# Many-head cross attention over 1601 keys: another timetable of preparation and result units, a lead of 16 bundles instead of 18, and idle transposes in fill and drain

**Trace summary.** One profiled execution on the slowest core, in us unless ns is written; L12 is line 12 of the kernel. 1 busy time (PEld: TensorE's weight loads), 2 busy tenths in 40 slices (PEclk: granted clock), 3 DMA queues, 4 the chain that ended last, 5 costly groups with the idle time before them and its releaser, 6 DMA issues. The chain is left out here.

```text
span 2902.1 us, 74278 instructions
## 1 busy us (share of the span) xinstructions
PE 2535.6 (87%) x31022; PEld 1708.5 (59%) x31022; DVE 1931.2 (67%) x6301; ACT 1407.3 (48%) x2596; POOL 435.2 (15%) x304
## 2 busy tenths in 40 slices
PE   7998854798999999999999999999969998988544
PEld 5776643455777556666666666666645555665423
DVE  5554413576311478888888888888588885556776
ACT  3442311465334345555555555555469953334521
POOL 1000022342000100000000000000008930753200
PEclk9998876899899989999999999999789999999866
DMA  7970231000000100000000100000012211990000
GB/s 238 332 271 11 81 93 32 8 3 18 8 22 15 43 25 25 31 31 25 25 25 25 36 25 25 25 25 14 2 41 94 89 37 65 355 353 19 2 0 15
DMA packets 73374, 189.52 MB, mean 65 GB/s; under 512 B 12130, under 2 KB 39717, under 8 KB 73008
## 3 DMA queue, kind: packets, MB, share of 16 engines
q1 hardware_dynamic: 64912, 156.68, 16.4%
q10 hardware_dynamic: 7104, 26.23, 2.5%
q0 software_dynamic: 1024, 1.85, 0.2%
HBM read 154.19 MB, written 30.79 MB: 64 GB/s over the span
## 5 line engine op out<-in xcount | busy, mean ns | idle before, releaser
L3174 DVE CUSTOM_DVE_ANT_0 L_xattn_junk<-L_xattn_ps_mx,L_xattn_shift 128x512 f32<-128x512 f32 (+1 forms) x1024 | 544.7, 569 | 140.0 <-issue 139.0
L3245 ACT ACTIVATE L_xattn_pT<-L_xattn_ps_st 128x512 f32<-128x512 f32 x768 | 417.1, 595 | 352.2 <-PE L_xattn_ps_st L3002 231.1
L3017 PE MATMUL L_xattn_ps_mx<-L_xattn_kT,L_xattn_qb 32*128 32x512 f32 (+1 forms) x2048 | 513.9, 554 | 1.2 <-DVE L_xattn_tops L3174 1.2
L3002 PE MATMUL L_xattn_ps_st<-L_xattn_qb,L_xattn_kT 32*128 32x256 f32 (+1 forms) x3328 | 471.4, 383 | 0.0
L3212 DVE TENSOR_TENSOR L_xattn_pT<-L_xattn_pT,L_xattn_capT 128x1024 f32<-128x1024 f32 (+1 forms) x325 | 362.1, 1115 | 18.3 <-ACT L_xattn_pT L3245 15.9
L3002 PEld LDWEIGHTS L_xattn_ps_st<-L_xattn_qb,L_xattn_kT 32*128 32x128 f32 (+1 forms) x3328 | 340.9, 185 | 7.0
L3067 PE MATMUL L_xattn_ps_pv<-L_xattn_pT,L_xattn_v 128*17 128x128 f32 x6656 | 266.9, 280 | 0.0
L3067 PEld LDWEIGHTS L_xattn_ps_pv<-L_xattn_pT,L_xattn_v 128*17 128x17 f32 x6656 | 150.8, 98 | 144.4 <-issue 114.4
L3017 PEld LDWEIGHTS L_xattn_ps_mx<-L_xattn_kT,L_xattn_qb 32*128 32x128 f32 x2048 | 169.3, 185 | 32.0 <-DVE L_xattn_tops L3174 27.1
L3029 PE MATMUL L_xattn_ps_st<-L_xattn_less,L_xattn_ones_b 3*128 3x512 bf16 x768 | 187.6, 390 | 0.5 <-ACT L_xattn_pT L3245 0.5
L2940 POOL TENSOR_TENSOR L_xattn_qb<-ln_sq,L_xattn_four 128x256 f32<-128x256 f32 x32 | 20.6, 645 | 993.8 <-PE L_xattn_ps_st L3002 989.1
(11 more groups left out here) (626 smaller groups left out, 4941.7 us busy)
## 6 DMA issues: line engine op xcount, KB each, us to landing
L_xattn_ctxT<-context_turned SPq DMA_DIRECT2D x64, 800.5 KB, 6.8
context_turned<-L_xattn_ctxT SPq DMA_DIRECT2D x32, 800.5 KB, 9.4
L_xattn_ctx<-in_ctx SPq DMA_DIRECT2D x32, 768.0 KB
L_xattn_ctx<-in_ctx ACTq DMA_DIRECT2D x32, 768.0 KB
L_attn_cc<-scratch_rows SPq DMA_DIRECT2D x32, 512.0 KB, 3.7
L_xattn_out_keys<-scratch_q SPq DMA_DIRECT2D x32, 200.1 KB, 10.0
L_ffn_w<-in_L_ffn_w SPq DMA_DIRECT2D x4, 1024.0 KB, 10.5
L_ffn_w<-in_L_ffn_W SPq DMA_DIRECT2D x16, 256.0 KB, 3.1
```

The costliest lines, as they stand in the source:

```text
L3002: last = nc.tensor.matmul(st[0:chunk[j], w % 3, 256 * c2:256 * c2 + 256], kT[n % 3][r:r + 32, P * j:P * j + chunk[j]], qb[n % 3][r:r + 32, ...
L3017: last = nc.tensor.matmul(mx[:, w % 3, to:to + width], qb[n % 3][32 * g:32 * g + 32, 2 * (p % 2):2 * (p % 2) + 2, :].rearrange("p h q -> p ...
L3174: last = nc.vector.tensor_tensor_reduce(out=junk[:, w % 3, to:to + width], in0=mx[:, w % 3, to:to + width], in1=shift[:, k0:k0 + width], s ...
L3245: nc.scalar.activation(pT[b % HELD][:, :, gi, :], st[:, w % 3, :].rearrange("p (c k) -> p c k", c=2), ACT.Exp)\
```

**Timings so far.**

| what | before |
|---|---|
| median of 3 runs | 2907.46 us (2895.34 to 2909.18) |
| the profiled execution: its own time, its span | 2903.92 us, 2902.1 us |
| mean granted TensorE clock | 0.921 |
| PE busy, DVE busy, ACT busy | 2535.6, 1931.2, 1407.3 us |
| first and last masked maximum of the stage | 990.6 and 2051.1 us |

**Computes.**

```python
def _L2_xattn_ref(query, key, value, mask, W_q, W_k, W_v, W_o):
    ...                                  # _split: [B, S, 128] -> [B, 16, S, 8]
    Q = _split(query @ W_q.T)
    K = _split(key @ W_k.T)
    V = _split(value @ W_v.T)
    scores = jnp.einsum('bhqd,bhkd->bhqk', Q, K) / jnp.sqrt(jnp.float32(D_K))
    scores = jnp.where(mask, -jnp.inf, scores)
    attn_w = jax.nn.softmax(scores, axis=-1)
    attn_w = jnp.nan_to_num(attn_w, nan=0.0)
    out = jnp.einsum('bhqk,bhkd->bhqd', attn_w, V)
    ...                                  # heads merged
    return merged @ W_o.T
...
x = x + _L2_xattn_ref(_layernorm(x, axis=-1), ctx_1024, ctx_1024, mask_1x1xSxS2_bk1, L2_xattn_W_q, ...)
```

**Change tried.**

`LEAD` goes from 18 to 16. `PREPARED` becomes a table by batch, counted from the batch's first bundle, that holds the values of batch 0 too; the units of the result come from `FINISHED`, and those of the last batch from `LAST_FINISHED`. The turning of the cap moves from bundle -12 to -9, the bundles masked by TensorE from 1, 4, 8, 11 to 0, 4, 7, 11. `kept_busy` puts two transposes into each bundle of the fill that has no unit, and three into each bundle of the drain. VectorE caps probabilities after the work of E1 and E3 in a bundle instead of before it. In `ln_tensor` eight transposes of the identity are left out in this stage at i = 2.

```diff
@@ ln_tensor
-        if i < 3:
+        if i < 3 and not (between and i == 2):
             for _ in range(8):
                 nc.tensor.transpose(tp[i % 2][:, 0:P], c.ident[:, :], c.ident[:, :])
@@ many_head_cross_attention
-    LEAD = 18
+    LEAD = 16
-    FIRST, LAST = -LEAD, ROUND * (B - 1) + ROUND + 10
+    FIRST, LAST = -LEAD, ROUND * B + 8
-    AHEAD = -LEAD - ROUND
-    PREPARED = {0: ("K", 0), 2: ("V", 0), 4: ("K", 1), 6: ("V", 1), 9: ("K", 2), 11: ("V", 2), 13: ("K", 3), 17: ("V", 3)}
-    FIRST_VALUES = {-17: 0, -15: 1, -13: 2, -11: 3}
-    CAP_TURNED = -12
-    ON_TENSOR = (1, 4, 8, 11)
+    PREPARED = {-20: ("K", 0), -18: ("K", 1), -15: ("K", 2), -13: ("V", 0), -12: ("K", 3), -11: ("V", 1), -8: ("V", 2), -3: ("V", 3)}
+    FINISHED = {-2: "M", 19: "E1", 21: "E2", 23: "E3"}
+    LAST_FINISHED = {-2: "M", 18: "E1", 19: "E2", 20: "E3"}
+    CAP_TURNED = -9
+    ON_TENSOR = (0, 4, 7, 11)
...
         def early(b):
-            for n in range(1, B):
-                i = b - ROUND * n - AHEAD
-                if i in PREPARED:
-                    kind, m = PREPARED[i]
+            for n in range(B):
+                kind, m = PREPARED.get(b - ROUND * n, (None, 0))
+                if kind == "V" or kind == "K" and n:
                     return kind, n, m
-            return ("V", 0, FIRST_VALUES[b]) if b in FIRST_VALUES else None
+            return None
         def late(b):
-            for kind, at in (("M", -3), ("E1", 18), ("E2", 20), ("E3", 22)):
-                n, off = divmod(b - at, ROUND)
-                if off == 0 and 0 <= n < B:
+            for n in range(B):
+                kind = (FINISHED if n < B - 1 else LAST_FINISHED).get(b - ROUND * n)
+                if kind:
                     return kind, n, 0
             return None
...
+            def kept_busy(b):
+                if b < 0 and not early(b) and not late(b) and b != CAP_TURNED:
+                    for _ in range(2):
+                        nc.tensor.transpose(st[:, 2, 0:P], c.ident[:, :], c.ident[:, :])
+                elif BUNDLES - LEAD < b < BUNDLES:
+                    if b == BUNDLES - LEAD + 1:
+                        pe.wait_ge(topped, 2 * BUNDLES)
+                    for _ in range(3):
+                        nc.tensor.transpose(mx[:, 0, 0:P], c.ident[:, :], c.ident[:, :])
...
                 prepare(early(b))
                 prepare(late(b))
+                kept_busy(b)
@@ VectorE, inside a bundle
-                ready = of_bundle(b - 1)
-                if ready and not masked_here(b - 1):
-                    cap_probabilities(b - 1, *ready)
                 unit = late(b)
                 ...                      # own_values at E1, sum into x at E3
+                ready = of_bundle(b - 1)
+                if ready and not masked_here(b - 1):
+                    cap_probabilities(b - 1, *ready)
```

More of the change, by code:

```diff
@@ L3137, in _ @@
                     pe.wait_ge(*A.at("q3"))
+                    pe.wait_ge(*V.at("q0"))
                     pe.wait_ge(ctx_in[1], 64)
```

**Estimate beforehand.** The prediction took TensorE to bound the stage. Its terms, 9 + 7 - 4.7 - 4 + 6 + 3, gave some 16 to 18 us less, if the even spread gives a little more: 2890 us, range 2871 to 2906.

**Outcome.** Change in run time: -0.26%.

| what | before | after |
|---|---|---|
| median of 20 runs | 2906.89 us | 2899.57 us |
| ratio after to before, 95% interval | | 0.9974 (0.9963 to 0.9985) |
| the profiled execution: its own time, its span | 2903.92, 2902.1 us | 2905.2, 2903.4 us |
| mean granted TensorE clock | 0.921 | 0.921 |
| PE, DVE, ACT busy | 2535.6, 1931.2, 1407.3 us | 2532.4, 1932.6, 1404.7 us |

The account below looks back on a forecast made before the run.

Parts of the forecast that it names:

- E1: Not a run or forecast term: work in a bundle, not defined further; the prediction says a keys unit no longer follows it directly.
- The fill: First bundles of the stage: units of keys and values go from 14 to 7, 16 bundles take 32 us, gain 7 us.
- The drain: Last maximum to last cap: 16 bundles at 2.3 us, three transposes each, and shorter tail, about 38 us, gain 9 us.
- The middle: Stretch between fill and drain: 4.7 us and 4 us added, about 6 us saved as a TensorE wait goes.
- two more bundles: Middle of the stage: two more bundles pass through it, costing 4.7 us.
- moved units: Middle of the stage: units that left the fill are done there instead, costing 4 us.
- the wait for `own` gone: Middle: a keys unit no longer right behind E1, so TensorE's wait for VectorE's `own` goes, about 6 us in 32 batches.
- The start and the tail: Stage's ends: last batch's result units at full clock and closer together, eight transposes left out at the start, about 3 us.
- The strongest way to the other side: Drain transposes don't hold the clock, costing 16 us; late maxima cost 10 us: about 2920 us; slower by over 0.5%: 0.10.
- Waits for late maxima: Each batch's start: maxima two bundles later make the first scores wait some 0.3 us, 10 us over 32 batches.

**Why the prediction was wrong.**

The prediction said 2890 us, a gain of some 17, with 2871 to 2906 as the range. The time is 2899.57 us, 7.3 us (0.26%) under the kernel before: inside the range and faster as forecast, with 10 us of the forecast gain missing. The main cause of the measured outcome is TensorE's clock at both ends of the stage. In the drain (the last bundles, which have no maxima) three idle transposes a bundle keep it full, and drain and tail are 14.2 us shorter. In the fill (the first bundles, which have maxima alone) it falls to half 4 us after the first maximum, and the fill is 6.5 us longer. The steps:

- **The fill, "16 bundles at about 2 us are 32 us, a gain of 7": this step failed.** Measured are 45.64 us, 2.85 us a bundle, a loss of 6.5. The step priced the thinned-out units of keys and values as work saved and gave no price to what their absence does to the clock. Before, each of the first eight bundles of the fill had a unit, and the granted clock stayed at 1.00 for 24 us; in the new table the first three have none, only two idle transposes each, and the clock falls to 0.50 some 4 us after the first maximum. It did so in all three profiled executions with this fill, which took 45.6, 45.6 and 45.9 us (the changed kernel, the same without the drain's transposes, the same with the eight transposes ahead of the fill put back); so those eight have no part in it. With five idle transposes instead of two the clock held for 28 us, the fill took 30.0 us and the kernel 2880.65 us, ratio to before 0.9910 (0.9891 to 0.9928). With none at all the fill took 39.8 us and the kernel 2890.32 us, ratio 0.9955 (0.9937 to 0.9973). With none and the old rhythm of units the clock held for 18 us and the fill took 33.8 us. The fill came out 13.6 us worse than forecast, more than the 10 us that the whole fell short; the drain gave some of it back.
- **What stays open in the fill.** The schedule doesn't decide alone when the clock falls. In a kernel with a lead of 18 and two transposes in each of its first five bundles, TensorE did the same work as in the changed kernel, record by record, up to 3.6 us after the first maximum, and its clock held for 18 us instead of 4.4. That five transposes mend the fill rests on all four times of that kernel, which lie below all 20 of the changed one; that the rhythm of the units held the clock before rests on one trace of each kernel.
- **The drain, idle transposes hold the clock and a bundle takes 2.3 us: right, and too small.** Measured are 34.0 us for 16 bundles, 2.13 us each, against 46.9 for 18; with the tail 14.2 us less. (16 times 2.3 is 36.8 us; the forecast put 38 us and a gain of 9.) With the three transposes alone removed the clock fell 8 us after the last maximum, the drain took 44.2 us, and the kernel took 2907.15 us, ratio to before 0.9995 (0.9982 to 1.0009). So 11.5 us of the drain and tail are the clock's, net of the transposes' own time. Four other kernels with these transposes and a lead of 16 had a drain of 34.0 us as well.
- **The middle, two more bundles (+4.7 us), moved units (+4 us), the wait for `own` gone (-6 us), in all +2.7 us: near.** Measured are +1.4 us. TensorE's wait for `own`, VectorE's values for the result, was 4.4 us in 21 batches, which is 6.7 us in 32 and not 6; it is 0.0 in the profile after. The single terms were not separated, and the clock disturbs the sum: the middle began with 10 us at half clock after, and with 5 us before.
- **The start and the tail, about 3 us less: right in kind.** Measured are 0.9 us from entry to first maximum and 1.3 us in the tail. Putting the eight transposes back cost 0.9 us again.
- **The strongest way to the other side, transposes that don't hold the clock in the drain: did not happen there,** but it is what happened in the fill, where the prediction didn't look for it. Waits for late maxima did not show: from 1200 to 1900 us TensorE is recorded busy 700.00 of 700 us after and 695.64 before. With the lead back at 18 and the new tables left, the kernel took 2929.94 us. The keys unit K2 is then needed in the bundle right after its own, and TensorE waits 0.39 us for it in every batch, of about 1.1 us lost; the rest was not traced. That run says that lead and table belong together, not what the lead alone is worth.

On idle transposes the Trainium skill, page "TensorE: Matmul & The Clock Gate", section "Part 4: PE-mode transpose", says that transpose-mode matmuls don't count as TensorE being busy in the same way and that the full clock doesn't engage for them. The runs here disagree, if these transposes run in that mode, which no row tells: the 128x128 f32 transposes, which stand in the profile as MATMUL, are all that was removed from the drain when its clock went from 1.00 to 0.50 and the drain from 34.0 to 44.2 us.

**What to carry to other kernels.**

Idle work that is to hold the clock must be shown to hold it, stretch by stretch: too little of it can be worse than none (in this fill two transposes a bundle took 5.8 us more than none, and five took 9.8 us less than none). One trace is not enough where the clock is near falling, as the same work kept it in one execution and lost it in another. Before thinning out real work in a stretch that another engine seems to bound, read the granted clock there and ask what work has been holding it. Judge a local change by marks inside its stage when the stretches ahead of it vary between executions by more than the change is worth, here 8 us against 7.

**What the runs showed of the hardware that was not expected.**

- A recorded busy share of 100% doesn't mean that the full clock is granted: in the fill TensorE was busy 10.00 of 10 us at 0.50. In the kernel with five transposes it was busy 4.00 of 4 us too, at 1.00. The granted clock has to be read for itself. Which property of the added work makes the difference was not tested.
- Equal work doesn't mean an equal clock: two profiled executions with the same 51 matmul records over 11.5 us, at the same times to 0.01 us, lost the full clock 4.4 us and 18 us after the first maximum.
- Once scores and values were worked on again, the full clock returned 2 us after bundle 0 in one kernel, 10 us in another with the same middle, and 18 us in a third. Between the first two the middle differs by 3.3 us. The third took 5.2 us longer than a kernel whose clock returned after 2 us, although its middle has four units fewer.
